# A ring of six chunks of gathered rows in place of four, in a recommendation kernel with attention over a history

## What was changed

The ring gets six places, and `copied` is awaited for the chunk six back. Row numbers are still loaded three chunks ahead, since DEPTH stays 4. The first four chunks are gathered ahead of the loop as before, and the loops of GpSimd and SyncE hold six chunks each. The padding at the end reaches up to chunk 111 (before: 107), and a group has at least six chunks (before: five). GpSimd zeroes the two new places at the start.

Three smaller things go with it. The ranking sums its columns with 15 fused operations in place of a product over all and a reduction. `look_up`, `to_natural` and the copy `cd_T` move from the third chunk into a fourth kind of chunk, and the wait for `pick_ready` from the first chunk's small product to `permute` and `layer1`. In the last group the turning of the next item, its products and `copy_rows` are left out, and in all groups the sum of the last chunk and the reciprocal come ahead of the next item's product.

```diff
-MIN_CHUNKS = DEPTH + 1
+RING = 6
+MIN_CHUNKS = DEPTH + 2
...
-        idx = [sb(f"idx{p}", [P, SLOTS], I32) for p in range(DEPTH)]
-        hist_in = sb("hist_in", [P, DEPTH, SLOTS, D])
+        idx = [sb(f"idx{p}", [P, SLOTS], I32) for p in range(RING)]
+        hist_in = sb("hist_in", [P, RING, SLOTS, D])
...
             def refill(t, p):
...
-                sp.dma_start(idx[(p + AHEAD) % DEPTH][:, :], rows_all[:, cols]
-                             ).then_inc(idx_loaded[(p + AHEAD) % DEPTH], 16)
+                sp.dma_start(idx[(p + AHEAD) % RING][:, :], rows_all[:, cols]
+                             ).then_inc(idx_loaded[(p + AHEAD) % RING], 16)
...
+            pool.memset(hist_in[:, DEPTH:RING, :, :], 0.0).then_inc(pool_zeroed, 1)
             pool.memset(rows_x[:, :, :, :], 1.0).then_inc(pool_zeroed, 1)
...
-            with pool.Fori(0, pool.snap((total + (DEPTH - 1)) // DEPTH - 1)) as i:
-                for p in range(DEPTH):
-                    used = pool.value_load(slots_of[0:1, bass.ds(i * DEPTH + (DEPTH + p), 1)], min_val=1, max_val=SLOTS)
+            with pool.Fori(0, pool.snap((total - DEPTH + (RING - 1)) // RING)) as i:
+                for q in range(RING):
+                    p = (DEPTH + q) % RING
+                    used = pool.value_load(slots_of[0:1, bass.ds(i * RING + (DEPTH + q), 1)], min_val=1, max_val=SLOTS)
                     pool.wait_ge(idx_loaded[p], (i + 1) * 16)
-                    pool.wait_ge(copied, i * (2 * DEPTH) + (2 * DEPTH + 2 * p + 2))
+                    pool.wait_ge(copied, i * (2 * RING) + (2 * DEPTH + 2 * q + 2))
...
             def chunk(g, t, kind, last=False):        # TensorE
...
                 if kind == 0:
-                    pe.wait_ge(pick_ready, g + 1)
...
+                if kind == 3:
+                    look_up(g)
+                    to_natural(g)
...
                 if last:
-                    turn_item(g + 1)
-                    pe.wait_ge(item_kept, g + 2)
-                    add_item(g + 1)
-                add_hist(t + 1)
+                    with pe.If(g < G - 1):
+                        turn_item(g + 1)
+                        pe.wait_ge(item_kept, g + 2)
+                        add_item(g + 1)
+                        add_hist(t + 1)
+                else:
+                    add_hist(t + 1)
...
-            chain(dve.tensor_tensor(
-                found[:, :, :], same[:, :, :],
-                psV[:, 0:W + 1].rearrange("p (o c) -> p o c", o=1).broadcast_to([P, G1, W + 1]), ALU.mult))
-            chain(dve.tensor_reduce(rank0[:, :], found[:, :, :], AX.X, ALU.add))
+            for g in range(G1):
+                ins = dve.scalar_tensor_tensor(out=found[:, g, :], in0=levels, scalar=level[:, g + 1:g + 2],
+                                               in1=psV[:, 0:W + 1], op0=ALU.is_equal, op1=ALU.mult,
+                                               accum_out=rank0[:, g:g + 1])
+            chain(ins)
...
-                dve.wait_ge(m0_ready, g * 2 + 2)
+                gather_logits(g)
                 pick_group()
-                gather_logits(g)
...
                 softmax(t5, last_chunk)
                 dve.wait_ge(landed, t5 + 2)
-                extract(g + 1, dve.compute_val(dve.snap((t5 + 1) % DEPTH)))
-                dve.wait_ge(item_kept, g + 2)
-                times_item(g + 1, t5 + 1)
+                extract(g + 1, dve.compute_val(dve.snap((t5 + 1) % RING)))
+                next_half = dve.compute_val(dve.snap(next_before % 2))
+                sum_before(next_before, next_half, last_half)
+                finish(g + 1, sum_of(next_half), next_before)
+                with dve.If(g < G - 1):
+                    dve.wait_ge(item_kept, g + 2)
+                    times_item(g + 1, t5 + 1)
```

More of the change, by code:

```diff
@@ L67, in build @@
     SPAN = MAXC * SLOTS
-    T = G * MAXC + DEPTH
+    T = G * MAXC + RING + DEPTH
     BASE = NU + NI
@@ L71, in build @@
     DUMMY = 2
-    NK = (G * MAXC + MAXC) * SLOTS
+    PADS = RING + DEPTH
+    NK = (G * MAXC + max(MAXC, PADS)) * SLOTS
     DC, DD = a["sizes"][4], a["sizes"][5]
@@ L261, in build @@
         e9 = psS[:, 32:32 + SLOTS + 1]
-        count_ps = psM0[:, 2 * P:3 * P]
+        count_ps = psM1[:, 2 * P:3 * P]
         first_loaded = sem("first_loaded")
@@ L289, in build @@
         tab_rested = sem("tab_rested")
+        counted = sem("counted")
         pick_ready = sem("pick_ready")
@@ L310, in build @@
         last_l3 = sem("last_l3")
-        idx_loaded = [sem(f"idx_loaded{p}") for p in range(DEPTH)]
-        gathered = [sem(f"gathered{p}") for p in range(DEPTH)]
+        idx_loaded = [sem(f"idx_loaded{p}") for p in range(RING)]
+        gathered = [sem(f"gathered{p}") for p in range(RING)]
         begun = sem("begun")
@@ L395, in _ @@
             sp.dma_start(mw[:, :], a["mlp"]).then_inc(mlp_loaded, 16)
-            seen_to = [sp.alloc_register(f"seen_to{p}") for p in range(DEPTH)]
+            seen_to = [sp.alloc_register(f"seen_to{p}") for p in range(RING)]
             AHEAD = DEPTH - 1
@@ L414, in _ @@
                     refill(p, p)
+            for p in range(DEPTH, RING):
+                sp.reg_mov(seen_to[p], 0)
             sp.wait_ge(slots_ready, 2)
             total = load_total(sp)
-            rounds = sp.snap((total + (DEPTH - 1)) // DEPTH)
-            with sp.Fori(1, rounds) as i:
-                for p in range(DEPTH):
-                    used = sp.value_load(slots_of[0:1, bass.ds(i * DEPTH + p, 1)], min_val=1, max_val=SLOTS)
+            rounds = sp.snap((total - DEPTH + (RING - 1)) // RING)
+            with sp.Fori(0, rounds) as i:
+                for q in range(RING):
+                    p = (DEPTH + q) % RING
+                    used = sp.value_load(slots_of[0:1, bass.ds(i * RING + (DEPTH + q), 1)], min_val=1, max_val=SLOTS)
                     sp.reg_add(seen_to[p], seen_to[p], sp.snap(used * 16))
@@ L424, in _ @@
                     sp.sem_inc(landed, 1)
-                    refill(i * DEPTH + p, p)
+                    refill(i * RING + (DEPTH + q), p)
             sp.sem_inc(landed, 1)
             last = sp.snap(rounds * 16)
-            refill(sp.snap(rounds * DEPTH), 0)
-            for p in range(DEPTH):
-                sp.wait_ge(idx_loaded[p], last)
+            for p in range(RING):
+                ahead = (p - DEPTH) % RING < AHEAD
+                sp.wait_ge(idx_loaded[p], sp.snap(last + 16) if ahead else last)
             sp.wait_ge(probs_ready, 1)
@@ L448, in _ @@
                     slot_row(p, j)
+            pool.wait_ge(pool_zeroed, 2)
             pool.wait_ge(plan_ready, 1)
@@ L469, in _ @@
             act.wait_ge(consts_loaded, 16)
+            act.activation(count_ps, iota, ACT.Copy).then_inc(counted, 1)
             act.wait_ge(first_loaded, 16)
@@ L493, in split @@
                 act.activation(v1[:, part, 0:L], z_nat[:, part, :], ACT.Copy).then_inc(z_ready, 1)
-            act.sem_inc(copied, 2 * DEPTH)
+            act.sem_inc(copied, 2 * RING)
             act.sem_inc(weighted, 1)
@@ L528, in _ @@
             act.wait_ge(weights_loaded, 16)
-            act.wait_ge(pool_zeroed, 1)
+            act.wait_ge(pool_zeroed, 2)
             act.wait_ge(ui_ready, 1)
@@ L532, in _ @@
             act.wait_ge(bias_done, 1)
-            act.activation(count_ps, iota, ACT.Copy)
             act.activation(bias_last[:, :], psM0[0:D, 0:1], ACT.Identity, bias=b0[0:D, :]).then_inc(bias_read, 1)
@@ L553, in chunk @@
                 other = act.snap((t + 1) % 2)
-                at = act.snap((t + 1) % DEPTH)
+                at = act.snap((t + 1) % RING)
                 act.wait_ge(l1_done, t + 1)
                 act.activation(h1[:, :], psL1[:, :], ACT.Relu, bias=b0).then_inc(h1_ready, 1)
+                if kind == 3:
+                    act.wait_ge(cd_done, g + 1)
+                    act.activation(cd_T[:, :], psX[0:3 * CD, 2 * P:3 * P], ACT.Copy).then_inc(cd_ready, 1)
                 if kind == 0:
@@ L580, in chunk @@
                     weigh(t)
-                    keep_item(g + 1)
-                    copy_rows(at, other)
+                    with act.If(g < G - 1):
+                        keep_item(g + 1)
+                        copy_rows(at, other)
                 else:
@@ L597, in chunk @@
                     act.activation(xT[:, 0:P], psX[:, 0:P], ACT.Copy).then_inc(early_ready, 1)
-                    act.wait_ge(cd_done, g + 1)
-                    act.activation(cd_T[:, :], psX[0:3 * CD, 2 * P:3 * P], ACT.Copy).then_inc(cd_ready, 1)
             def layer0(slot):
@@ L618, in _ @@
                 chunk(g, act.snap(before + 2), 2)
+                chunk(g, act.snap(before + 3), 3)
                 last_chunk = load_last(act, g)
-                with act.Fori(3, last_chunk) as c:
-                    chunk(g, act.snap(before + c), 3)
-                chunk(g, act.snap(before + last_chunk), 4, last=True)
+                with act.Fori(4, last_chunk) as c:
+                    chunk(g, act.snap(before + c), 4)
```

(55 more changed lines are left out.)

## The program it belongs to

```python
u_emb, i_emb = user_W[user_id], item_W[item_id]          # 64 wide
c_emb, d_emb = cat_W[item_category], dur_W[item_dur_bkt] # 16 and 8 wide
hist = hist_W[history_seq]                               # (B, 200, 64), numbers clipped to the last row, 62500
t = i_emb[:, None, :]
feat = concatenate([hist, t, hist * t, hist - t], -1)
h = relu(feat @ aW0 + ab0)                               # 256 -> 64
h = relu(h @ aW1 + ab1)                                  # 64 -> 32
scores = where(history_seq == 0, -1e9, (h @ aW2 + ab2)[..., 0])
pooled = einsum('bl,bld->bd', softmax(scores), hist)
x = concatenate([u_emb, i_emb, c_emb, d_emb, user_dense, item_dense, pooled], -1)
h = relu(x @ mW0 + mb0)                                  # 244 -> 256
h = relu(h @ mW1 + mb1)                                  # 256 -> 128
y = sigmoid((h @ mW2 + mb2)[..., 0])
```

## Baseline

| | before |
|---|---|
| median of 3 runs | 1055.49 us (1054.89 to 1055.70) |
| the profiled execution | 1057.73 us, span 1055.8 us, mean granted TensorE clock 0.841 |
| busy: TensorE, its weight loads | 753.4 us (71%), 422.5 us (40%) |
| busy: VectorE, ScalarE | 674.5 us (64%), 406.2 us (38%) |
| busy: GpSimd | 764.7 us (72%), 810 instructions |
| chain that ended last | GpSimd 36%, issue 19%, TensorE 4% |
| DMA | 30.37 MB, mean 29 GB/s |

### One profiled run, no edit

How to read it: one execution, slowest core, us unless ns; L and a number is a source line. 1 busy time by engine, 2 the same in 40 slices (tenths; PEclk the granted TensorE clock), 3 DMA queues, 4 the chain that set the end, 5 groups by cost and what they waited for, 6 DMA issues and landing times.

```text
span 1055.8 us, 17052 instructions
## 1 busy us (share of the span) xinstructions
PE 753.4 (71%) x3417; PEld 422.5 (40%) x3418; DVE 674.5 (64%) x2067; ACT 406.2 (38%) x913; POOL 764.7 (72%) x810
## 2 busy tenths in 40 slices
PE   4367787868787887776676877677777674777665
PEld 2144343535343544443343434334344342434433
DVE  7767667676767676657475676757667474664543
ACT  6323544444443433333333444333434243333333
POOL 5756677777777777777777777777777777777770
PEclk9668997989797868888886898888889798877887
DMA  4116211111111111111111111111111111111121
GB/s 147 26 20 22 26 27 27 26 27 26 27 27 27 27 27 27 27 27 26 27 27 26 27 27 27 27 27 27 27 27 27 26 27 27 27 26 27 27 25 3
DMA packets 42615, 30.37 MB, mean 29 GB/s; under 512 B 28704, under 2 KB 28848, under 8 KB 42608
## 3 DMA queue, kind: packets, MB, share of 16 engines
q0 software_dynamic: 25728, 26.40, 15.5%
q1 hardware_dynamic: 16880, 3.90, 1.7%
HBM read 29.79 MB, written 0.01 MB: 28 GB/s over the span
## 4 chain that ended last, share of the span: by engine, by line
POOL 36%; issue 19%; PE 4%; POOLq 3%; DMA 1%; ACT 1%; DVE 1%; ACTq 0%; DVEq 0%; SPq 0%
POOL hist_in L439 36%; POOLq L454 2%; DMA hist_in<-in_table,idx 1%; PE psL L677 1%; PE psL L682 1%; PE psT L665 1%; PE psL L755 1%; ACT hist_pe L510 0%; POOLq L459 0%; PE psS L784 0%; POOLq L452 0%; ACT rows_x L516 0%; PE psX L672 0%; POOLq L456 0%; DMA idx<-rows_all 0%
## 5 line engine op out<-in xcount | busy, mean ns | idle before, releaser
L439 POOL DMA_INDIRECT hist_in<-in_table,idx x804 | 763.4, 950 | 263.9 <-issue 242.0
L677 PE MATMUL psL<-itemT,aw 128*128 (+1 forms) x216 | 150.8, 789 | 9.6 <-ACT itemT L521 9.6
L665 PE MATMUL psT<-cst,hist_pe 128*128 128x128 f32 x432 | 82.6, 322 | 88.9 <-ACT hist_pe L510 88.7
L978 DVE TENSOR_TENSOR pT<-psT,itemT 128x512 f32<-128x512 f32 x108 | 74.7, 692 | 109.2 <-ACT hT L571 78.7
L682 PE MATMUL psL<-hT,aw 128*128 128x512 f32 x216 | 142.9, 749 | 0.0
L992 DVE TENSOR_REDUCE rows_x<-prod 128x585 f32 (+1 forms) x108 | 129.5, 1199 | 17.0 <-DVE prod L987 14.7
L755 PE MATMUL psL<-pT,aw 128*128 128x512 f32 x214 | 129.1, 689 | 7.8 <-DVE pT L978 5.5
L763 PE MATMUL psL<-h,aw 128*64 128x256 f32 x428 | 74.5, 429 | 75.7 <-ACT h L556 75.5
L556 ACT ACTIVATE h<-psL,aw 128x512 f32<-128x512 f32 x107 | 73.5, 687 | 140.8 <-PE psL L755 140.3
L987 DVE TENSOR_TENSOR prod<-rows_x,psS 128x585 f32<-128x585 f32 x108 | 82.8, 766 | 65.7 <-ACT psS L549 36.7
L549 ACT ACTIVATE psS<-score,neg_max 128x9 f32<-128x9 f32 x107 | 29.1, 272 | 201.8 <-DVE neg_max L1109 201.8
(11 more groups left out here) (210 smaller groups left out, 1042.7 us busy)
## 6 DMA issues: line engine op xcount, KB each, us to landing
hist_in<-in_table,idx POOLq DMA_INDIRECT x804, 2.4
idx<-rows_all SPq DMA_DIRECT2D x108, 4.0 KB
hist_nat<-in_history SPq DMA_DIRECT2D x3, 500.0 KB, 6.0
mw<-in_mlp SPq DMA_DIRECT2D x1, 658.5 KB, 7.4
aw<-in_attention SPq DMA_DIRECT2D x1, 420.5 KB, 7.4
cst<-in_consts SPq DMA_DIRECT2D x1, 348.5 KB, 3.1
side_nat<-in_side SPq DMA_DIRECT2D x1, 272.0 KB, 6.7
first<-in_first SPq DMA_DIRECT2D x1, 132.0 KB, 2.3
```

The costliest lines, as they stand in the source:

```text
L439: pool.indirect_dma_start(out=hist_in[:, p, j, :], out_offset=None, in_=a["table"], in_offset=bass.IndirectOffsetOnAxis(ap=idx[p][:, j:j + ...
L665: ins = pe.transpose(psT[:, q * P:(q + 1) * P], hist_pe[:, q * P:(q + 1) * P], ident)
L677: pe.matmul(psL1[:, :].rearrange("p (q n) -> p q n", q=PAIRS), w_item, item, start=True, stop=False)
L978: dve.tensor_tensor(pT[:, :].rearrange("p (q n) -> p q n", q=PAIRS), psT[:, :].rearrange("p (q n) -> p q n", q=PAIRS), item, ALU.mult).the ...
```

## Forecast, written ahead of the run

The prediction took GpSimd's gathers as the bound: 1055.5 - 15.2 (ring waits) + 2 (full ring) - 2.5 (shorter end) = about 1039.8 us, stated as 1039 for earlier arithmetic, 8 times in 10 between 1034 and 1048 us.

## On the chip

The edit saved 1.0% of the run time.

The changed kernel takes 1044.61 us (median of 4 runs, 1042.75 to 1047.47) against 1055.60 us before (4 runs, 1054.89 to 1055.85). The ratio is 0.9899, with a 95% interval of 0.9876 to 0.9923: 11.0 us or 1.0% faster. The forecast was 1039 us, between 1034 and 1048. The runs after lie 4.7 us apart, those before 1 us.

The account below looks back on a forecast made before the run.

Parts of the forecast that it names:

- What bounds the kernel: After preparation, GpSimd issuing one gather per slot sets the time: 804 x 1.244 is about 1,000 us.
- The ring removes 15.2 us: GpSimd's 7 waits for a buffer to be copied out, 14.3 us of them in the first 130 us, go: 15.2 us.
- The shorter ranking and the moved look-up only help engines that wait anyway: Ranking and look-up changes touch only engines already waiting; no time was counted for them.
- It may meet a full ring again and give back 2 us: In groups with few slots GpSimd may find all six places taken again; 2 us added back.
- The end is 2.5 us shorter: Last group: two product pairs leave the path, sum comes earlier, late transpose no longer waits for TensorE; some 2.5 us.
- The four padding chunks hide: At the end, four added gathers behind the last needed one hide under the 24 us following its landing.
- the feared 24 us: Rival: GpSimd's six-chunk loop lengthens each gap by 0.03 us, 24 us over 804 gathers, about 1062 us; slower given 0.03.
- an earlier start of the arithmetic: Arithmetic starts a little earlier and may spare the full ring; about 1039.8 was lowered to 1039 us.

Follow-up runs that it names:

- the repeat: The changed kernel run once more with nothing edited: 1045.03 us, ratio 0.9903 to the kernel before on the same chip.

## Review

### Why the forecast had the direction right and the size too large

**The main cause.** The kernel became 1.0% faster because GpSimd, which issues 803 needed gathers back to back, no longer stands still in the first 110 us. In the traces its waits for a free place in the ring of gathered rows, beyond the gap of 0.3 us between any two gathers, fell from 13.1 us to nothing, and the last gather that the result needs starts 13.0 us earlier. Two parts of the change do this together. With the ring of six alone the kernel was 4.5 us faster; with only the wait for the ranking moved off the first chunk's path it was 5.3 us faster; with both 8.8 us. The shorter work at the end of the last group adds about 2 us. The changed kernel with its ring set back to four kept 8.4 us of the gain and lost about 1.8 us.

**What bounds the kernel: right.** The forecast had GpSimd's gathers as the bound, 1.244 us each from start to start. In the traces before and after, the step from one gather to the next is 1.2485 us, waits and slow single gathers aside, and a GpSimd that finished its last needed gather 13.0 us earlier gave a span 14.8 us shorter. The Trainium skill, in Perfetto Trace Analysis, under DMA Instruction — SWDGE (GPSIMD), says that the end the profiler reports for such a transfer is the end of descriptor generation and not of data movement. The trace agrees: a gather is shown busy for 0.94 us and lands 2.4 us (median) after its issue.

**"The ring removes 15.2 us": the step that was mis-sized, on two counts.** The forecast took off 15.2 us of waiting for places in the ring. First, this total counts the whole idle time in 7 gaps, but 0.3 us stand in every gap anyway. Without them it is 15.2 - 7 x 0.3 = 13.1 us, and the gathers moved by 13.0 us. Second, that figure comes from an execution of 1057.73 us, 2.2 us longer than the timed median of 1055.49 us from which it was taken off. The waits may be shorter in a typical run of the kernel before, but no such run was traced, and where its 2.1 to 2.2 us lie stays open.

**"The shorter ranking and the moved look-up only help engines that wait anyway": a wrong attribution.** The diff also moves a wait, and the forecast passed it by. TensorE stood 16.3 us in the first chunk, waiting for the ranking (VectorE's ordering of the requests by the rows they need), and ScalarE's copies out of the ring were queued behind it; GpSimd in turn waited for these copies. With the wait moved and the ring still at four, the second chunk's copy starts at 51.58 us in place of 65.70 us and the time falls by 5.3 us. For the shorter ranking and the fourth kind of chunk themselves the forecast is neither shown nor refuted: the changed kernel with the old end, which has them, and the kernel before with only the ring and the moved wait, which lacks them, both have the ratio 0.9914 to before, with intervals of about 2 us on either side. In the traces they may help a little. The ranking's result starts to be written at 58.21 us in place of 59.56 us, and the wait for the third group's row numbers, 2.9 us without them, is 0, 0 and 1.2 us in the three traces with them and a ring of six.

**"It may meet a full ring again and give back 2 us": wrong in kind.** The forecast put the two added places at some 15 us of gathers; they are 16 gathers of 1.25 us, 20 us. With six places GpSimd never came near a full ring: the nearest copy was done 14.8 us before its place was needed, by the trace of the changed kernel. What it met was the end of the sorted row numbers. A group's first slots are sorted in the second chunk of the group before, so a GpSimd that runs ahead reaches the third group before its numbers exist. That took 5.6 us with the ring alone, 2.9 us with ring and moved wait, and 0 and 1.2 us in two traces of the full change. So the larger ring is of full use only where the first groups' arithmetic starts earlier too.

**"The end is 2.5 us shorter": right in mechanism, somewhat large, with a cost left out.** The product pairs (2.07 and 1.55 us) are gone and the final sum comes first, but the end shrank by 1.5 to 1.8 us from the kernel before to the changed one, and putting the old end back cost 1.6 us by the medians and 2.2 us by the traces on that chip. What the forecast left out is TensorE's clock. Before, TensorE was busy for 3.45 us of the 4 us from 1044 to 1048 us, and the final layers ran at a granted clock of 1.00 (2.4 GHz). In the changed kernel it was busy for 1.69 us of the 5 us from 1027 to 1032 us, and the final layers ran at 0.50 (1.2 GHz). Their four groups of matmuls on the chain took 3.67 us in place of 2.30 us, so 1.4 us of what the shorter work saved came back.

**The four padding chunks hide, and the longer loop costs nothing: right.** The padding's last gather starts at 1027.84 us, and the store still waits 6.3 us for the probabilities. The gap between gathers is 0.30 us as before, so the feared 24 us did not come. (Added to the forecast of 1039 us they make 1063 us, not the 1062 us that it named.)

**The sum.** The forecast was 16.5 us under before: 15.2 and 2.5 us, less 2 us for a full ring, and 0.8 us for an earlier start of the arithmetic. The traces give 13.0 + 1.8 = 14.8 us. The medians give 11.0 us, because the profiled execution of before lies 2.1 us above its median and that of after 1.9 us below: 14.98 - 2.13 - 1.86 = 10.99 us. So 4.0 of the 5.6 us between forecast and measurement are the distances of the two profiled executions from their medians. The 2 us taken for a ring that was never full brought the forecast nearer to the measurement by luck. In the second trace of the changed kernel, 2.1 of its 2.3 us more are on GpSimd: 1.2 us of waiting for row numbers and most of the rest slower gathers near 46 us. The slowest run, 1047.47 us, was not traced; what it lost stays open.

### What to carry to other kernels

When a producer waits for a buffer, look at what held up the consumer's copy before counting on more buffers: here moving one wait on TensorE was worth about as much as two more places, and the deeper ring alone ran into the next producer up, the sort of the row numbers. From a total of waits take off the gap that stands between instructions anyway. Compare the profiled execution's time with the timed median before subtracting its waits from that median. When work leaves TensorE just ahead of its last matmuls, read the granted clock there: a part of the saving can come back.

### What the runs showed of the hardware that was not expected

GpSimd's gathers are as regular as a clock (1.2485 us from start to start before, after and in the repeat), but the step differs slightly between executions and chips: 1.2498 to 1.2500 us in three other kernels and 1.2504 to 1.2505 us in the two on the other chip, which makes 1.0 to 1.6 us over 802 steps. Two slow gathers stand in every trace. The fifth takes 1.72 us. The one issued near 50 us takes 2.9 us (3.7 us once), and it goes by the time rather than by the gather: it is the 34th in five traces and the 33rd in three. What happens at that time was not looked into. And the last gather needed takes 4.9 and 5.1 us to land, before and after, where the median is 2.4 us; what delays it was not tried. The median matmul of the first final layer takes 275 ns in all five traces with the old end and 421 ns in all three with the new one; the granted clock over the final layers is 1.00 in the kernel before and 0.50 in the changed one.
